# A fused attention and expert block on eight cores: the first token half by tiles, a narrower power, an earlier mask transfer and new order tables

**Profiler page.** One profiled execution on the slowest core, in us unless ns is written; L12 is line 12 of the kernel. 1 busy time (PEld: TensorE's weight loads), 2 busy tenths in 40 slices (PEclk: granted clock), 3 DMA queues, 4 the chain that ended last, 5 costly groups with the idle time before them and its releaser, 6 DMA issues.

```text
span 113.7 us, 2764 instructions; the slowest of 8 cores (112.3 to 113.7 us)
## 1 busy us (share of the span) xinstructions
PE 104.0 (91%) x844; PEld 90.5 (80%) x844; DVE 94.9 (83%) x300; ACT 77.8 (68%) x186; POOL 88.9 (78%) x115
## 2 busy tenths in 40 slices
PE   4948799999999999999999994999999999999871
PEld 4936697888878877868886994999999888998760
DVE  5489869879989898995999775899999789988842
ACT  1315577877989986989766872878998698854000
POOL 7199979779998581878789793699999999589900
PEclk9999999999999999999999999999999999999999
DMA  1794011011465453062330328000260000000003
GB/s 22 190 204 147 0 49 43 9 35 35 119 146 129 109 180 92 6 123 68 91 92 0 95 70 305 0 0 3 71 280 30 0 0 0 6 0 0 0 0 92
DMA packets 9037, 8.07 MB, mean 71 GB/s; under 512 B 1288, under 2 KB 7488, under 8 KB 9024
## 3 DMA queue, kind: packets, MB, share of 16 engines
q1 hardware_dynamic: 8448, 7.65, 23.9%
q10 hardware_dynamic: 576, 0.26, 0.9%
HBM read 6.84 MB, written 0.28 MB: 63 GB/s over the span
## 4 chain that ended last, share of the span: by engine, by line
PE 74%; DMA 10%; DVE 8%; POOL 2%; issue 2%; ACT 2%; SPq 0%; DVEq 0%
PE shared L1629 10%; PE st_ps L1655 10%; PE pv_ps L1672 8%; PE shared L1723 4%; DMA junk<-masks 4%; PE shared L1725 4%; PE shared L1724 4%; DMA early<-in_x_dram 3%; PE pv_ps L1744 3%; PE pv_ps L1741 3%; PE pv_ps L1742 3%; PE st_ps L1741 3%; PE st_ps L1744 2%; PE st_ps L1742 2%; DMA masks<-m_t 2%; PE shared L1567 2%
## 5 line engine op out<-in xcount | busy, mean ns | idle before, releaser
L1426 DVE CUSTOM_DVE_ANT_0 junk<-shared,mask 128x384 f32<-128x384 f32 (+2 forms) x64 | 28.0, 486 | 3.6 <-PE shared L1629 2.2
L1296 ACT ACTIVATE p<-st_ps 128x384 f32<-128x384 f32 (+1 forms) x48 | 24.1, 528 | 3.5 <-PE st_ps L1655 2.9
L1221 POOL TENSOR_TENSOR w_lo<-w_raw,w_hi 128x512 fp32r<-128x512 f32 x16 | 21.2, 1327 | 5.2 <-DVE w_hi L1434 3.6
L1629 PE MATMUL shared<-kz,q 128*128 128x512 f32 (+3 forms) x49 | 17.6, 398 | 1.0 <-DVE qn L1426 0.5
L1655 PE MATMUL st_ps<-q,kz 128*128 128x256 f32 x96 | 17.9, 278 | 0.0
L1215 POOL TENSOR_SCALAR_AFFINE_SELECT p<-p 128x256 f32<-128x256 f32 x32 | 12.9, 417 | 6.0 <-ACT p L1296 5.7
L1655 PEld LDWEIGHTS st_ps<-q,kz 128*128 128x128 f32 x96 | 15.2, 189 | 2.0 <-ACT p L1296 0.8
L1113 POOL TENSOR_TENSOR kz<-p,kz 128x256 fp32r<-128x256 f32 (+1 forms) x15 | 13.8, 939 | 0.8 <-ACT p L1341 0.4
L1113 POOL TENSOR_TENSOR kz<-early,kz 128x256 fp32r<-128x256 f32 x15 | 12.1, 823 | 2.4 <-DVE early L1519 1.9
L1723 PE MATMUL shared<-x,w_lo 128*128 128x256 f32 (+1 forms) x44 | 13.5, 306 | 0.0
L1725 PE MATMUL shared<-x,w_hi 128*128 128x256 f32 (+1 forms) x44 | 13.0, 296 | 0.0
(11 more groups left out here) (149 smaller groups left out, 303.5 us busy)
## 6 DMA issues: line engine op xcount, KB each, us to landing
w_raw<-in_w_dram SPq DMA_DIRECT2D x16, 256.0 KB, 3.5
p<-masks SPq DMA_DIRECT2D x2, 768.0 KB, 7.0
kz<-x SPq DMA_DIRECT2D x24, 32.0 KB, 1.9
junk<-masks SPq DMA_DIRECT2D x2, 256.0 KB, 5.1
early<-in_x_dram SPq DMA_DIRECT2D x2, 128.0 KB, 3.8
wqkv_s<-in_wqkv_dram ACTq DMA_DIRECT2D x1, 192.0 KB, 3.5
out_dram<-xr SPq DMA_DIRECT2D x1, 128.0 KB, 1.9
wo_s<-in_wo_dram SPq DMA_DIRECT2D x1, 64.0 KB, 3.2
```

The lines of the kernel that those rows point to most:

```text
L1221: g.tensor_tensor(w_lo[:, n, part], w_raw[:, step[1] % WRAW, :], w_hi[:, n, part].bitcast(F32), ALU.subtract).then_inc(w_lo_ready, 1)
L1296: a.activation(p[:, s % 2, h, 4 * u:4 * u + w // P, :].rearrange("p b q -> p (b q)"), st_ps[:, n % 2, 0:w], ACT.Exp, scale=scale).then_inc ...
L1426: last = v.tensor_tensor_reduce(out=junk[:, n % 2, part], in0=bank_of(step)[:, part], in1=mask[:, S - w:S], op0=ALU.add, op1=ALU.min, scal ...
L1629: last = t.matmul(bank_of(step)[:, at:at + len(heads) * w].rearrange("p (h k) -> p h k", k=w), q1[:, g, i * P:(i + 1) * P], kz[:, g, heads ...
```

**Old kernel.**

| what | before |
|---|---|
| median of three runs | 116.33 us (115.69 to 117.48) |
| profiled execution, its own time | 115.45 us |
| span of its slowest core | 113.7 us (cores 112.3 to 113.7) |
| TensorE busy | 104.0 us (91%) |
| VectorE busy | 94.9 us (83%) |
| GpSimd busy | 88.9 us (78%) |
| ScalarE busy | 77.8 us (68%) |
| chain that ended last | TensorE 74%, DMA 10%, VectorE 8% |

**Task.**

```python
x = x + _L0_attn_ref(_layernorm(x), ln_w, ln_b, wq, wk, wv, wo)
x = x + _L0_ffn_ref(_layernorm(x), W_gate, W1, b1, W2, b2)

# _L0_attn_ref(x): 16 heads of 8, causal
y = (x - mean) * ln_w / sqrt(var + EPS) + ln_b
q, k, v = y @ wq, y @ wk, y @ wv                  # per head
weights = softmax(q @ k.T / sqrt(8) + causal)
return (weights @ v) @ wo + x

# _L0_ffn_ref(x): 8 experts, the two best gates of each token count
gate = x @ W_gate
mask = softmax(where(gate >= second_largest(gate), gate, -inf))
h = relu(x @ W1[e] + b1[e])                       # 128 -> 512, all experts
y = h @ W2[e] + b2[e]                             # 512 -> 128
return (y * mask).mean(over experts)
```

**Patch.** Six things change together. The first token half is loaded as two tiles on two queues (SyncE and ScalarE), with `wqkv` behind the norm's weight and bias. The power on GpSimd is raised on two columns instead of four; the other two follow in `XR`. The first half's tiles are turned, scaled (tile 0 by ScalarE, tile 1 by VectorE), projected to K and split one by one, tile 0 through the `pv_ps` bank. The masks of the first half are stored and read back ahead of the last weight load instead of behind it. Three matmuls on the identity (`WARM`) are added, and the tables of TensorE, VectorE and GpSimd are new; that of ScalarE stays.

```diff
+MASKS_AT = 15
 TENSOR_MOVED = {('YT', 0): -0.99,
     ('KP', 0): -0.97,
-    ('KS', 0, 0, 256): -0.9329,
+    ('KS', 0, 0, 256): -0.955,
...
-VECTOR_MOVED = {('KP', 0): -0.935,
+VECTOR_MOVED = {('KP', 0): -0.9615,
...
 POOL_MOVED = {('PM', 0, 0): -0.5713,
-    ('PM', 0, 1): 0.1956,
-    ('XR', 0): 0.9624,
+    ('XR', 0): -0.2868,
+    ('PM', 0, 1): -0.2853,
...
+    rules += [(-0.91595, ("WARM", 3))]                                    # TensorE
+    rules += [(-0.995, ("BN", 0)), (-0.966, ("BN", 1)), (-0.963, ("YT", 0))]   # VectorE
...
         @block.sync
-            for half in range(2):
-                tiles = slice(2 * half, 2 * half + 2)
-                sp.dma_start(xb[:, tiles, :], x_t[:, tiles, :]).then_inc(x_loaded[half], 16)
+            def load_masks(half):
+                cols = slice(half * HALF, half * HALF + HALF)
+                sp.wait_ge(m_t_ready, half + 1)
+                sp.dma_start(masks[half:half + 1, :].rearrange("a (e s) -> (a e) s", e=E), m_t[:, cols]).then_inc(masks_stored, 16)
+                sp.wait_ge(masks_stored, 16 * (half + 1))
+                for part, (first, count, to) in enumerate(((0, 2, first_masks), (2, E - 2, later_masks))):
+                    if half == 0 and part == 1:
+                        sp.wait_ge(o_copied, LAST + 1)
+                    run = count * HALF
+                    sp.dma_start(to[:, half * run:half * run + run],
+                                 masks[half:half + 1, first * HALF:first * HALF + run].broadcast_to([P, run])).then_inc(masks_loaded[half][part], 16)
+            sp.dma_start(xb[:, 0, :], x_t[:, 0, :]).then_inc(x_loaded[0], 16)
+            sp.dma_start(xb[:, 2:4, :], x_t[:, 2:4, :]).then_inc(x_loaded[2], 16)
...
+                if at == MASKS_AT:
+                    load_masks(0)
                 if at >= WRAW:
                     sp.wait_ge(w_lo_ready, at - WRAW + 1)
...
-            for half in range(2):
...
+            load_masks(1)
...
         @block.gpsimd                                   # LN1, then XR
-                    g.tensor_tensor(rs[:, half, :, :].rearrange("p a t -> p (a t)"), rs_in[:, half, :, :].rearrange("p a t -> p (a t)"),
-                                    half_neg[:, :], ALU.pow).then_inc(rs_ready, 1)
+                    g.tensor_tensor(rs[:, half, 0, :], rs_in[:, half, 0, :], half_neg[:, 0:2], ALU.pow).then_inc(rs_ready, 1)
...
+                    pool.wait_ge(var_ready, half + 1)
+                    g.tensor_tensor(rs[:, half, 1, :], rs_in[:, half, 1, :], half_neg[:, 0:2], ALU.pow).then_inc(rs1_ready, 1)
+                    pool.wait_ge(rs1_ready, half + 1)
...
         @block.scalar                                   # CONST, YT, KP
-                    act.dma_start(wqkv_s[:, :], wqkv).then_inc(wqkv_loaded, 16)
+                    act.dma_start(xb[:, 1, :], x_t[:, 1, :]).then_inc(x_loaded[1], 16)
                     act.dma_start(lnw[:, :], ln_w.rearrange("(d a) -> d a", a=1)).then_inc(norm_loaded, 16)
                     act.dma_start(lnb[:, :], ln_b.rearrange("(d a) -> d a", a=1)).then_inc(norm_loaded, 16)
+                    act.dma_start(wqkv_s[:, :], wqkv).then_inc(wqkv_loaded, 16)
...
+                    act.wait_ge(norm_loaded, 32)
+                    if half == 0:
+                        act.wait_ge(yt_first_filled, 1)
+                        a.activation(y_t[:, 0:P], pv_ps[:, 0, 0:P], ACT.Identity, bias=lnb[:, 0:1],
+                                     scale=lnw[:, 0:1]).then_inc(yt_first_ready, 1)
+                        return
...
+                    if k == "KP" and half == 0:
+                        act.wait_ge(k_first_filled, 1)
+                        a.activation(kq_hi[:, 0, 0:P], pv_ps[:, 1, 0:P], copy).then_inc(k_first_hi_ready, 1)
+                        first = P
...
         @block.vector                                   # BN, YT, LN1, KP
+                elif k == "BN":
+                    for i in range(2 * half, 2 * half + 2):
+                        dve.wait_ge(x_loaded[min(i, 2)], 16)
+                        last = v.bn_stats(stats[:, i, :], xb[:, i, :])
+                    last.then_inc(ln1_step, 1)
+                elif k == "YT":
+                    dve.wait_ge(norm_loaded, 32)
+                    work_full(dve, step)
+                    v.tensor_scalar(y_t[:, P:HALF], bank_of(step)[:, P:HALF], lnw[:, 0:1], lnb[:, 0:1], ALU.mult,
+                                    ALU.add).then_inc(y_t_ready, 1)
...
-                    v.tensor_scalar(rs_in[:, half, 1, :], var, EPS, None, ALU.add)
                     v.tensor_scalar(rs_in[:, half, 0, :], var, 1.0 + EPS, EPS * EPS, ALU.mult, ALU.add).then_inc(ln1_step, 1)
+                    v.tensor_scalar(rs_in[:, half, 1, :], var, EPS, None, ALU.add).then_inc(var_ready, 1)
...
+                    if n == 0 and half == 0:
+                        dve.wait_ge(k_first_hi_ready, 1)
+                        v.tensor_tensor(kq_lo[:, n, 0:P], pv_ps[:, 1, 0:P], kq_hi[:, n, 0:P].bitcast(F32), ALU.subtract)
+                        cols = slice(P, HALF)
...
         @block.tensor                                   # YT, KP
+                        alone = half == 0 and i == 0
+                        last = t.transpose(pv_ps[:, 0, 0:P] if alone else bank[:, i * P:(i + 1) * P], yn[:, 2 * half + i, :], ident[:, :])
...
+                    if k == "KP" and half == 0:
+                        pe.wait_ge(yt_first_ready, 1)
+                        t.matmul(pv_ps[:, 1, 0:P], wqkv_s[:, at:at + P], y_t[:, 0:P], start=True, stop=True).then_inc(k_first_filled, 1)
+                        pe.wait_ge(y_t_ready, 1)
+                        t.matmul(bank[:, P:HALF], wqkv_s[:, at:at + P], y_t[:, P:HALF], start=True, stop=True).then_inc(work_filled, 1)
+                        return
```

More of the change, by code:

```diff
@@ L148 @@
     ('KP', 0): -0.97,
-    ('KS', 0, 0, 256): -0.9329,
+    ('KS', 0, 0, 256): -0.955,
+    ('QS', 0, 0, 256): -0.9244,
+    ('KS', 1, 0, 256): -0.9159,
     ('MX', 0, 0, 0): -0.9159,
[L151 to L156, removed]
+    ('KS', 2, 0, 256): -0.9129,
+    ('MX', 0, 1, 0): -0.9098,
+    ('QS', 1, 0, 256): -0.8978,
+    ('MX', 0, 2, 0): -0.8938,
     ('MX', 0, 3, 0): -0.8837,
@@ L159 @@
     ('MX', 1, 0, 0): -0.846,
[L160 to L165, removed]
+    ('KS', 3, 0, 256): -0.7245,
+    ('QS', 2, 0, 256): -0.6531,
+    ('QS', 3, 0, 256): -0.6174,
+    ('ST', 0, 0, 0): -0.5817,
+    ('MX', 1, 1, 0): -0.4133,
+    ('ST', 0, 1, 0): 0.8234,
+    ('MX', 1, 2, 0): 1.064,
+    ('YT', 1): 1.247,
+    ('ST', 0, 2, 0): 1.4301,
     ('MX', 1, 3, 0): 1.7023,
[L167 to L170, removed]
+    ('ST', 0, 3, 0): 1.7975,
+    ('MX', 2, 0, 0): 1.7989,
     ('KP', 1): 2.0521,
[L172 to L183, removed]
+    ('NMT', 1): 3.822,
+    ('QP', 1): 3.8463,
+    ('MX', 2, 1, 0): 3.8706,
+    ('ST', 1, 0, 0): 4.0094,
+    ('VP', 0): 4.2856,
+    ('KS', 0, 256, 256): 4.5618,
+    ('ST', 1, 1, 0): 6.0486,
+    ('QS', 0, 256, 256): 6.3243,
+    ('MX', 2, 2, 0): 6.3703,
+    ('MX', 3, 0, 0): 6.4162,
+    ('ST', 1, 2, 0): 6.5081,
     ('MX', 2, 3, 0): 6.5797,
@@ L186 @@
     ('NMT', 2): 7.1281,
-    ('MX', 3, 0, 0): 7.2063,
-    ('MX', 3, 1, 0): 8.2308,
-    ('VP', 1): 8.256,
+    ('MX', 3, 1, 0): 7.3212,
+    ('ST', 1, 3, 0): 7.5143,
+    ('KS', 1, 256, 256): 8.1542,
+    ('VP', 1): 8.2181,
     ('ST', 2, 0, 0): 8.2812,
     ('MX', 3, 3, 0): 8.427,
[L192 to L196, removed]
+    ('NT', 0): 8.431,
+    ('MX', 3, 2, 0): 8.5808,
+    ('ST', 2, 1, 0): 8.6806,
     ('PV', 1, 0): 11.4273,
@@ L215 @@
+    ('MX', 4, 0, 1): 11.576,
+    ('ST', 2, 2, 0): 11.8193,
+    ('ST', 2, 3, 0): 12.0626,
+    ('MX', 4, 1, 0): 12.0692,
+    ('NMT', 3): 12.0757,
+    ('MX', 4, 1, 1): 13.7749,
+    ('MX', 4, 2, 0): 13.7854,
+    ('QS', 1, 256, 256): 13.8411,
+    ('ST', 3, 0, 0): 13.8449,
+    ('MX', 4, 2, 1): 14.0955,
+    ('QS', 2, 256, 256): 14.0955,
+    ('ST', 3, 1, 0): 14.0955,
+    ('MX', 4, 3, 0): 14.0956,
+    ('MX', 4, 3, 1): 14.0956,
+    ('ST', 3, 2, 0): 14.0957,
+    ('ST', 3, 3, 0): 14.3783,
     ('PV', 2, 0): 14.5296,
@@ L233 @@
-    ('ST', 4, 1, 1): 17.4227,
-    ('NT', 1): 17.7981,
-    ('MX', 6, 0, 0): 18.4957,
+    ('MX', 5, 0, 0): 14.5928,
+    ('MX', 5, 0, 1): 15.5941,
+    ('NMT', 4): 15.5955,
+    ('MX', 5, 1, 0): 15.7373,
+    ('B1T',): 15.8079,
+    ('MX', 5, 1, 1): 15.8785,
+    ('ST', 4, 0, 0): 15.8798,
+    ('MX', 5, 2, 0): 15.9147,
+    ('ST', 4, 0, 1): 15.9493,
+    ('KS', 3, 256, 256): 15.9839,
+    ('MX', 5, 2, 1): 16.0185,
+    ('ST', 4, 1, 0): 16.0876,
+    ('QS', 3, 256, 256): 16.1566,
+    ('MX', 5, 3, 0): 17.5757,
@@ L236 @@
+    ('MX', 5, 3, 1): 18.2844,
+    ('ST', 4, 1, 1): 18.3178,
+    ('NT', 1): 18.3511,
+    ('MX', 6, 0, 0): 18.4228,
     ('ST', 4, 2, 0): 18.5546,
     ('PV', 3, 0): 18.5558,
[L238 to L257, removed]
+    ('PV', 3, 1): 18.6508,
+    ('ST', 4, 2, 1): 18.7459,
+    ('MX', 6, 0, 1): 18.7476,
+    ('ST', 4, 3, 0): 18.7493,
+    ('MX', 6, 1, 0): 18.7697,
+    ('NMT', 5): 18.7799,
```

(462 more changed lines are left out.)

334 lines of the change are left out of this document (64 added, 270 removed).

**After the run.** The edit saved 3.1% of the run time.

The changed kernel took 112.31 us (median of 4 runs, 111.95 to 112.76) against 116.08 us before (median of 4 runs); the ratio is 0.969 with a 95% interval of 0.963 to 0.975, so about 3.6 us less. The profiled execution took 112.44 us with a span of 110.7 us (before: 113.7 us).

What follows compares the result with a forecast made beforehand. TensorE hardly rests from 17 to 105 us, so time falls only where its fixed order stands still. From 116.33 us, minus 0.8 (start) and 1.4 (masks), gives 114.1 us, range 112.7 to 116.0.

Steps and rivals of the forecast that it cites:

- the tail: End of the kernel, where TensorE's fixed order stands still: the change was said to leave it alone, so no gain was counted.
- The other table entries: New order tables: a few dozen steps move where TensorE is already full; counted as nothing either way, only as width.
- The masks: Half-1 norm around 70 us: an earlier, faster mask store removes most of TensorE's 1.48 us gap; 1.5 to 2 us, counted 1.4.
- The start: Start-up chain: shorter power, split scaling and earlier x together save about 0.8 us, an estimate; not all need arrive.
- a shorter power: Start-up chain: the power on two columns takes 0.71 us instead of 1.06 us on four, so 0.35 us leaves.
- a scaling split over two engines: Start-up chain: ScalarE's 0.56 us scaling split, with tile 0's K projection begun early, saves 0.2 to 0.4 us.
- an earlier x: Start-up chain: VectorE's statistics wait for x until 4.53 us; two half-size loads may bring 0 to 0.4 us.
- The rival: Attention and experts: reordered lists and added steps make TensorE wait about 1.5 us each, ending near 117.2 us; no own chance.

**Why the prediction was wrong.**

The direction was right, but the 114.1 us forecast and their range of 112.7 to 116.0 lie above the measured 112.31 us (116.08 us before).

**The step that failed: the tail.** The prediction said that the change leaves the tail alone. It does not: the new table of TensorE puts the step `OA`, the turn of two tiles of the expert sum, behind the last two `L2` steps, the second matmuls of the experts' last two chunks. TensorE works its list in order, so before the change `OA` waited 1.07 us for VectorE, the two `L2` steps stood behind it though their inputs did not depend on it, and VectorE then waited 1.51 us for their result. With this one entry alone moved the kernel's time was 0.984 of that before (0.979 to 0.990), and the mean span of a core at full clock (a mean granted clock of 0.995 or more) fell by 1.4 us from 113.1 us; the whole change has 0.969. It is the largest single cause of the gain, and it was a line of the full diff. The Trainium skill, page "PSUM — Partial Sum Buffer", section "Engine vs sequencer instructions", says that matmuls start and complete in program order; the trace agrees, since the `L2` matmuls began at 109.02 us, behind `OA` at 108.56 us.

**The other table entries.** The prediction gave the new tables nothing either way. With the new start, the early masks and the late `OA`, and every other entry old, a core at full clock took 110.5 us; with the new entries 109.7 us: 0.7 us more that the sum lacked. ScalarE's table belongs to them: the section on the change says that it stays, but 87 of its entries differ. Where in attention or the experts the 0.7 us arise is open. One trace of each kernel shows one place that bears on the slowest core: TensorE's longest wait at the second half's norm was 1.27 us with the old entries and 0.67 us with the new ones, while its mean over the eight cores was about 0.5 us in both.

**The masks, counted 1.4 us.** The prediction let the masks be stored earlier and faster, so that TensorE waits less at the second half's norm. The mechanism was right: an earlier store (59.97 instead of 61.89 us, of which 1.27 us because the mask itself was written earlier), done in 1.31 instead of 2.60 us, and TensorE's wait at the second half's norm down from 1.48 to 0.65 us in the profile. The size was not: with only the masks moved, the mean core took 0.7 us less and the kernel's time stayed as it was (ratio 0.998). The prediction kept the read-back at 4.83 us. With only the masks moved it landed 3.5 to 6.7 us after its issue, and where it took 6.7 us TensorE still waited 1.47 us. The slowest core sets the time, so a gain that only some cores have need not be in it.

**The start, counted 0.8 us.** The prediction added up a shorter power, a scaling split over two engines and an earlier x. With only the start changed a core took 0.3 us less, ratio 0.995. One term was too small: the statistics began 1.23 us earlier on the slowest core (0.7 to 1.8 us over all cores), not 0 to 0.4. One was too large: the power on two columns took 0.83 us there, so 0.23 us left the chain and not 0.35. But most of it was lost on the way. Before, TensorE stood idle for 1.23 us ahead of the first turn; after, its warm-up matmuls, fixed ahead of that turn, held it until 6.86 us, though VectorE had begun to normalise at 5.51 us. On a core of the same profile whose warm-up was through earlier the turn began at 5.87 us. This is read from the trace and was not tried by itself. On that core the late place of the weights cost more: the K projection waited 2.21 us for `wqkv`, the weights of Q, K and V.

**The sum, and some luck.** On a core at full clock the whole change takes about 3.3 us less. The tail (1.4), the masks (0.7), the start (0.3) and the other entries (0.7) make 3.1 us of it. The prediction counted masks and start 1.2 us too high, which by luck hid part of the 2.1 us that it gave to nothing.

**What the sum did not have: the clock.** In the kernel before, 60 of 264 cores had a mean granted clock under 0.99, and in 10 of 17 runs the slowest core was one of them; with the whole change it was 0 of 32 cores. The slowest core's mean span fell by 3.8 us (114.4 to 110.6), 0.5 us more than that of a core at full clock. That the clock gives these 0.5 us is an estimate and was not tried by itself.

**The rival.** The prediction's way to the other side, that added work on GpSimd and VectorE makes TensorE wait in its full stretches, did not come: from 17.1 to 62 us TensorE was idle 0.30 us after and 0.33 us before, from 76 to 105.4 us 0.02 and 0.00 us.

**What to carry to other kernels.**

In a table of places, look first at the entries at the end of the program and at steps that wait: a step that waits for another engine, put ahead of steps that need nothing from it, holds them for its whole wait (here 1.07 us, and VectorE 1.51 us behind them), and one entry can outweigh many. Price a gain on the slowest core, over all cores of the profile: a transfer whose landing varies by 3 us from core to core can give a mean gain that the time doesn't show. A wait can also cost the clock behind it: after waits of 1.5 to 1.9 us three cores ran at half clock for some microseconds. Where a load comes earlier, check what the next engine's fixed list holds at that moment.
